# Attention's first pass: where the mask is added to the scores before their maximum is taken

**Profile.** How to read it: one execution, slowest core, us unless ns; L and a number is a source line. 1 busy time by engine, 2 the same in 40 slices (tenths; PEclk the granted TensorE clock), 3 DMA queues, 4 the chain that set the end, 5 groups by cost and what they waited for, 6 DMA issues and landing times. The chain is left out here.

```text
span 1041.2 us, 17853 instructions
## 1 busy us (share of the span) xinstructions
PE 893.3 (86%) x5607; PEld 761.9 (73%) x5616; DVE 750.1 (72%) x1453; ACT 394.1 (38%) x745; POOL 422.9 (41%) x486
## 2 busy tenths in 40 slices
PE   3399999999927686699987789977889999999998
PEld 1399999999925576488875655436578888888887
DVE  5888888888627878666777766535687777767676
ACT  4356666666414323322344255555611111111110
POOL 3177777877710335164534732300032222333222
PEclk9699999999969887899988899997999999999999
DMA  7336113134151000230003920000000101001002
GB/s 270 106 121 201 64 40 122 47 133 165 45 176 56 1 1 1 76 119 1 1 1 67 184 65 1 2 1 16 16 17 15 30 15 30 20 26 30 15 0 81
DMA packets 50299, 61.80 MB, mean 59 GB/s; under 512 B 8014, under 2 KB 37768, under 8 KB 50248
## 3 DMA queue, kind: packets, MB, share of 16 engines
q1 hardware_dynamic: 43464, 43.85, 13.2%
q0 software_dynamic: 6336, 17.31, 6.9%
q10 hardware_dynamic: 448, 0.01, 0.0%
HBM read 47.26 MB, written 7.60 MB: 53 GB/s over the span
## 5 line engine op out<-in xcount | busy, mean ns | idle before, releaser
L2068 POOL TENSOR_TENSOR e_hl<-e_h32sb,e_hh 128x512 fp32r<-128x512 f32 x68 | 88.2, 1297 | 270.8 <-DVE e_hh L2270 270.8
L2237 ACT ACTIVATE e_silusb<-psum 128x512 f32<-128x512 f32 x68 | 40.6, 598 | 240.2 <-PE psum L2124 240.1
L2352 DVE SCALAR_TENSOR_TENSOR y<-psum,comb,y 128x256 f32<-128x256 f32 x272 | 112.2, 475 | 0.2 <-issue 0.2
L2267 DVE TENSOR_TENSOR e_h32sb<-psum,e_silusb 128x512 f32<-128x512 f32 x68 | 47.0, 691 | 73.8 <-PE psum L2124 59.9
L443 ACT ACTIVATE e_u<-psum,e_bias 128x256 f32<-128x256 f32 x152 | 63.8, 472 | 94.2 <-PE psum L342 85.2
L1928 DVE TENSOR_REDUCE at_mn<-psum 128x4 f32<-128x512 f32 x64 | 42.9, 687 | 25.6 <-PE psum L1600 25.1
L2124 PE MATMUL psum<-act_hi,e_w0h 128*128 128x512 f32 x144 | 57.4, 399 | 0.3 <-ACT e_silusb L2237 0.3
L2124 PE MATMUL psum<-act_hi,e_w0l 128*128 128x512 f32 x144 | 56.7, 394 | 0.0
L2124 PE MATMUL psum<-act_lo,e_w0h 128*128 128x512 f32 x144 | 56.5, 392 | 0.0
L352 PE MATMUL psum<-e_w3h,e_h2h 128*128 (+1 forms) x160 | 47.9, 299 | 8.6 <-issue 8.2
L1324 POOL TENSOR_TENSOR qpl<-ff_h32sb,qph 128x512 fp32r<-128x512 f32 x24 | 33.9, 1417 | 48.1 <-DVE qph L1352 48.1
(11 more groups left out here) (516 smaller groups left out, 3216.4 us busy)
## 6 DMA issues: line engine op xcount, KB each, us to landing
e_raw<-in_W SPq DMA_DIRECT2D x16, 512.0 KB, 7.0
e_raw<-in_W SPq DMA_DIRECT2D x8, 1024.0 KB, 6.2
y<-in_x SPq DMA_DIRECT2D x4, 512.0 KB, 9.0
v_tok<-in_xT SPq DMA_DIRECT2D x4, 512.0 KB, 7.7
y<-y_rows SPq DMA_DIRECT2D x4, 512.0 KB, 7.0
v_tok<-y_rows SPq DMA_DIRECT2D x4, 512.0 KB, 7.9
v_tok<-in_x SPq DMA_DIRECT2D x4, 512.0 KB, 9.3
e_raw<-in_w_gate SPq DMA_DIRECT2D x16, 128.0 KB, 2.2
```

Of the source, the lines that this page charges most:

```text
L2068: pool.tensor_tensor(hh[1][:, s % HS, :], h32[:, s % 2, :], hh[0][:, s % HS, :], ALU.subtract).then_inc(hsp, 1)
L2237: act.activation(sl_sb[:, s % 2, :], ps[s % 2][:, :], ACT.Silu).then_inc(esil, 1)
L2267: dve.tensor_tensor(h32[:, s % 2, :], ps[2 + s % 2][:, :], sl_sb[:, s % 2, :], ALU.mult).then_inc(h32d, 1)
L2352: dve.scalar_tensor_tensor(out=y[:, i, :], in0=ps[4 + j][:, 0:D], scalar=comb[:, i, bass.ds(2 * t + out_s // G, 1)], in1=y[:, i, :], op0=A ...
```

**Timings so far.**

| what | value |
|---|---|
| median of 3 runs | 1044.02 us (1041.67 to 1048.57) |
| profiled execution, its own time | 1043.08 us |
| profiled execution, its span in the trace | 1041.2 us |
| TensorE busy | 893.3 us, 86% of the span |
| VectorE busy | 750.1 us, 72% |
| ScalarE busy | 394.1 us, 38% |
| GpSimd busy | 422.9 us, 41% |
| maxima of the first pass (L1928) | 64 instructions, 42.9 us, starting between 581.5 and 663.5 us |
| mean granted TensorE clock | 0.937 of full speed |

**Task.**

```python
# x: (2, 1024, 256), 16 heads of 16; mask: (1024, 1024), True = left out
q, k, v = (proj(Wq), proj(Wk), proj(Wv))
scores = jnp.einsum('bhsd,bhtd->bhst', q, k) * scale
scores = jnp.where(mask[None, None, :, :], -jnp.inf, scores)
attn = jax.nn.softmax(scores, axis=-1)
out = jnp.einsum('bhst,bhtd->bhsd', attn, v)
```

**Change tried.** TensorE writes the mask to the first two heads of the bank only (256 columns in place of 512); the matmul of the other pair of heads starts its accumulation by itself. VectorE takes the maximum of the first two heads by one reduction, and for each of the other two it runs one `tensor_tensor_reduce`, which adds the mask to the scores in the bank and takes the maximum of the sums. The barrier before two loads of biases in the linear attention stage also uses another semaphore, with the same number of operations ahead of it.

```diff
-                    sp.wait_ge(ff_padded, 2)
+                    sp.wait_ge(ones, 8)
...
-                        pool.memset(ff_b[n][:, FC - 1:FC], 0.0).then_inc(ff_padded, 1)
+                        pool.memset(ff_b[n][:, FC - 1:FC], 0.0).then_inc(ones, 1)
...
-                        pe.matmul(bank, identb[:, :], mb[:, u, :].unsqueeze(1).to_broadcast([P, HB, P]), start=True, stop=False)
+                        pe.matmul(bank[:, 0:2 * P], identb[:, :], mb[:, u, :].unsqueeze(1).to_broadcast([P, 2, P]), start=True, stop=False)
                         for n in range(2):
                             pair = c * (HC // 2) + 2 * h2 + n
                             last = pe.matmul(bank[:, n * 2 * P:(n + 1) * 2 * P],
                                              stacked(pair)[0:CP, b * S + u * P:b * S + (u + 1) * P],
                                              ks[0:CP, pair, b, :, :].rearrange("p i t -> p (i t)"),
-                                             start=False, stop=n == 1)
+                                             start=n == 1, stop=True)
                         last.then_inc(sps, 1)
...
                         dve.wait_ge(sps, j * NAT + a + 1)
-                        dve.tensor_reduce(mn[:, unit % 2, u, h2 * HB:(h2 + 1) * HB], ps[a % 3].rearrange("p (h t) -> p h t", t=P),
-                                          AX.X, ALU.max).then_inc(red, 1)
+                        h0 = h2 * HB
+                        dve.tensor_reduce(mn[:, unit % 2, u, h0:h0 + HB // 2],
+                                          ps[a % 3][:, 0:2 * P].rearrange("p (h t) -> p h t", t=P), AX.X, ALU.max)
+                        for n in range(HB // 2, HB):
+                            last = dve.tensor_tensor_reduce(out=ps[a % 3][:, n * P:(n + 1) * P], in0=ps[a % 3][:, n * P:(n + 1) * P], in1=mb[:, u, :],
+                                                            scale=1.0, scalar=-3.0e38, op0=ALU.add, op1=ALU.max,
+                                                            accum_out=mn[:, unit % 2, u, h0 + n:h0 + n + 1])
+                        last.then_inc(red, 1)
```

More of the change, by code:

```diff
@@ L765, in stage_linear_attention @@
             ff_bin, ff_hps = ff_head
-            ff_padded, ff_hi, ff_split = sem("la_ffpadded"), sem("la_ffhi"), sem("la_ffsplit")
+            ff_hi, ff_split = sem("la_ffhi"), sem("la_ffsplit")
             qps, qact, qsum, qhi = sem("la_qps"), sem("la_qact"), sem("la_qsum"), sem("la_qhi")
```

**Forecast.** The prediction took VectorE to bound the first pass's first 22 steps and TensorE the 42 interleaved ones. Its terms, +5 (VectorE's longer step) - 5 (TensorE's saving) + 3 (queueing), gave +3 us: 1047 us, range 1040 to 1061.

**Effect.** Change in run time: +0.45%.

The changed kernel takes 1051.77 us (median of 28 runs, 1047.27 to 1053.30); the kernel before took 1046.11 us in the 28 runs beside them. The ratio is 1.0045, with a 95% interval of 1.0033 to 1.0057: slower by 4.7 us (3.5 to 6.0), the ratio times the median of before, as in all that follows (the two medians alone lie 5.7 us apart). The profiled execution of the changed kernel took 1050.21 us, with a span of 1048.3 us.

A forecast was written before the change was run, and what follows sets the result against it.

The forecast's parts named there:

- VectorE sets the pace of the first 22 steps: First pass, first 22 steps: VectorE is the bound, busy 18.32 of 22 us, and TensorE waits, so TensorE saves nothing there.
- The first 22 steps lose 5 us: First 22 steps: VectorE pays 290 ns more a step, 6 us, of which perhaps 1 us fits into idle time: +5 us.
- overlap that leaves the stretch a loss of 2 us: Alternative outcome, first 22 steps: fused operations overlap, only 2 us lost; interleaved steps save 5 us in full: 1041 us.
- A fused operation of 400 ns or more: Opposite risk, whole first pass: a step then costs 1.2 us, VectorE holds the whole pass: about 1061 us.
- TensorE saves 5 us in the 42 interleaved steps: Steps interleaved with the second pass, paced by TensorE: 256 fewer mask columns save 0.12 us a step, 5 us over 42.
- VectorE's queue takes 3 us of it back: Interleaved 42 steps: maxima queue up where VectorE finishes a unit, so TensorE waits more for banks: +3 us.

**Why the prediction was right, and where its terms were off.**

**Main cause.** The change is slower because VectorE needs longer for a step of the first pass, and VectorE sets the pace of the first 22 of the 64 steps. A step went from 0.60 us (one reduction of four heads) to 0.79 us (one reduction of two heads, two fused add-and-maximum operations, two reads of the accumulator). With the change in the first 22 steps alone the kernel took 1053.18 us against 1047.83 (+5.7 us, 3.5 to 8.0); with the change in the other 42 alone, 1047.31 (no difference that can be measured). With VectorE's part alone, TensorE writing the whole mask as before, it took 1050.72 us against 1047.58 (+4.5), and its trace has 4.0 of these in the stretch of the first 22 steps: 28.42 us in place of 24.45. From the step alone it would be 22 x 0.19 = 4.2, less what fits into VectorE's waits. A lower clock of TensorE adds to it, 3.2 us in the traces.

**The forecast.** 1047 us, 3 us more than before, was forecast; measured were 4.7 us more by the ratio, a median of 1051.77 us beside 1046.11 for the kernel before. Some 2 us of the distance between 1047 and 1051.77 is that the kernel before itself took 1046.11 us in 28 runs and not 1044.02 as in the three that stood ahead of it.

**"VectorE sets the pace of the first 22 steps": right, on a thin reading.** It rested on VectorE being busy 18.32 of 22 us; in the same row TensorE is busy 18.38. What shows it are the runs: TensorE's part alone left the stretch as it was (24.38 us in place of 24.45), VectorE's part alone added 4.0 us to it.

**"The first 22 steps lose 5 us": right in its place, for two reasons that cancel.** The prediction took a step's growth as 290 ns, from durations of single instructions (975 ns against 687). Successive instructions on VectorE overlap: a reduction recorded with 687 ns lets the next begin after 0.60 us, and the new step of five instructions takes 0.79 us from start to start, though its records add up to 1.32 us. The growth is 0.19 us, 4.2 us over 22 steps, against 6 us. So the step was mis-sized by a third; the forecast's 5 us comes close to the 5.4 us found there only because a lower clock, which it did not have, made up the rest. That is luck. Of the prediction's two other outcomes, overlap that leaves the stretch a loss of 2 us (1041 us in all) came true in part: the fused operations do overlap, but the reduction that they replace did so too. A fused operation of 400 ns or more (1061 us in all) is met by the records, 309 and 140 ns, but not by the time from start to start, 0.21 and 0.25 us. The Trainium skill, page "VectorE: DVE Perf Modes", section "Two Vector instructions with no wait between them", says that an operation which also writes out its accumulator is two instructions, and that it is a held instruction that starts only when every earlier one has finished. This trace fits both (two accumulator reads of 140 ns a step, and the 0.33 us between the starts of a reduction recorded with 420 ns and the operation behind it).

**What the prediction had not foreseen: TensorE's clock.** The rest of the stretch's growth, 5.4 us in the trace, came with a lower clock. In the changed kernel the granted clock was 0.72 over the first 22 steps and 0.80 over the next seven, in the kernel before 0.93 and 1.00. Ahead of that fall TensorE had shorter mask matmuls and waited for VectorE to return its banks. At 1.2 GHz, eight matmuls that turn the maxima took 1.86 us in place of 1.03, and the seven interleaved steps 8.47 us in place of 6.87. An unused matmul of 512 columns put into each of steps 11 to 21 brought the clock of the seven steps back to 1.00 (that of the first 22 to 0.82) and made the two stretches 3.2 us shorter in the trace; the same filler in the kernel before made no difference that can be measured (1047.55 us against 1047.58). Of the eight traces, the seven steps ran below full clock in just the three kernels in which the first 22 steps had shortened mask matmuls and no filler (0.80, 0.81, 0.81; the others all 1.00), also where VectorE did its old work. That last trace, though, is of the slowest of its 12 executions, with the lowest clock. The mean clock of the whole kernel over all executions tells the usual case: 0.931 with the whole change (30 executions) and with it in the first 22 steps alone (6); 0.935 with TensorE's part alone, 0.935 with VectorE's part alone and 0.935 with the change in the 42 steps alone (12 each), 0.935 and 0.936 in the kernel before. So by these means the clock is lower in the usual execution only where both parts meet in the first 22 steps, thinner work on TensorE and a slower VectorE. By timing the filler gave back 0.8 us (3.9 us slower than before in place of 4.7, with intervals that overlap), so how much of the 4.7 us is the clock in the usual execution stays open. The Trainium skill, page "TensorE: Matmul & The Clock Gate", section "A second HAM failure mode: psum-queue depth-cycling", tells of a matmul kernel that goes round PSUM banks with short idles between its groups and swings between the two clock levels. The traces here agree as far as they go: TensorE's weight loads waited 4.2 us for VectorE over the first 22 steps in place of 1.6, and the clock was 0.72 in place of 0.93.

**"TensorE saves 5 us in the 42 interleaved steps": the mechanism was right, its size too large by the traces.** With TensorE's part alone (VectorE reducing four heads at once, the mask left out of the maximum of two of them) the kernel took 1043.29 us against 1047.83, 3.9 us less (2.5 to 5.2). The step from one mask matmul to the next fell from 0.94 to 0.82 us, as forecast, but not at every step. The last 34 steps took 49.33 us in place of 50.87: 1.5 us, 0.05 a step. Once in four steps, behind the matmuls that turn the values back and wait for ScalarE's copy, the gap grew from 1.36 to 1.45 us, and the gaps of 2.15 and 1.81 us in which the maxima are turned stayed as they were. The seven steps ahead of these took 6.87 us in place of 7.62 in the trace of the kernel with the interleaved steps changed alone. The traces so give 2.3 us for the 42 steps; the timing's interval reaches up to the 5 us forecast.

**"VectorE's queue takes 3 us of it back": over-sized.** With VectorE's part alone the last 34 steps took 51.68 us in place of 50.87, 0.8 us more. The place was right: two gaps between mask matmuls grew, where VectorE finishes a unit and TensorE turns its maxima, from 3.74 to 4.07 us and from 3.61 to 4.06, and no other by more than 0.02. Elsewhere VectorE had room: it was busy 31.6 of 50.9 us before and 38.8 of 50.1 after, by records that overlap.

**The whole.** Per stretch, in us against the kernel before:

| kernel | first 22 steps | next 7 | last 34 | sum | by timing |
|---|---|---|---|---|---|
| VectorE's part alone | +4.0 | 0.0 | +0.8 | +4.8 | +4.5 |
| TensorE's part alone | -0.1 | +0.7 | -1.5 | -0.9 | -3.9 |
| both, TensorE kept busy | +3.9 | -0.8 | -0.8 | +2.3 | +3.9 |
| both (the change) | +5.4 | +0.9 | -0.8 | +5.5 | +4.7 |

The forecast's sum was +5 - 5 + 3. The traces have +4.0 (VectorE's step) + 3.2 (clock: 29.88 - 28.32 and 8.47 - 6.87) - 1.6 (TensorE's saving less VectorE's queue, as in the trace with the interleaved steps changed alone, 56.94 in place of 58.49) = +5.6, of which 5.5 were found. The forecast of the direction and of about the size was right, by three terms that were each too large by the traces and partly cancel, and one, the clock, that was missing. TensorE's part alone has its slow seven steps (+0.7) from that one slow execution.

The changed barrier of the bias loads is not needed for the loss: the kernels with the old barrier and the change in the first 22 steps, or VectorE's part alone, lost as much. It wasn't tried by itself.

**What to carry to other kernels.**

Before work is moved from TensorE to another engine, find for each stretch which of the two sets the pace: here the 42 steps that TensorE paced gained 1.6 us in the trace and nothing that the timing could tell, and the 22 that VectorE paced lost 4.0 us to VectorE's longer step alone. The price of an instruction inside a full queue is the distance between starts, not the duration in its record: 0.60 us against 687 ns for the reduction. And where TensorE is left with less work while it waits for a slower engine, look at the granted clock of the stretch and of the one behind it, in all executions and not in the traced one alone: here it was 0.931 over the whole kernel in place of 0.936.

**What was unexpected of the hardware.**

- A `tensor_tensor_reduce` of 128 elements out of PSUM is two instructions on VectorE: the operation itself (312 ns median, 0.21 and 0.25 us from its start to the next one in the timeline shown) and a read of the accumulator (140 ns) that takes up no time of its own beyond that there: the next operation starts with it, at 601.14 and 601.39 us.
- TensorE's granted clock in the interleaved steps, in which it has no idle time, went with what it had done in the stretch ahead of them: over the first seven of them it was 0.80 in the changed kernel, 1.00 in the same kernel with eleven unused matmuls more, in one trace of each.
- Seven kernels whose code up to the first mask matmul differs at most in one barrier reached it between 582.3 and 585.3 us, and the profiled execution of before at 579.9 us. Two traces of single executions can't settle differences of 2 to 3 us between stages that the change doesn't touch.
